# SyncE's first loads in another order, the second pack of constants in two ranges on SyncE, and other places for the steps of every engine

**Trace summary.** One profiled execution on the slowest core, in us unless ns is written; L12 is line 12 of the kernel. 1 busy time (PEld: TensorE's weight loads), 2 busy tenths in 40 slices (PEclk: granted clock), 3 DMA queues, 4 the chain that ended last, 5 costly groups with the idle time before them and its releaser, 6 DMA issues.

```text
span 152.8 us, 2622 instructions; the slowest of 8 cores (147.9 to 152.8 us)
## 1 busy us (share of the span) xinstructions
PE 124.7 (82%) x793; PEld 67.4 (44%) x793; DVE 102.8 (67%) x280; ACT 91.0 (60%) x168; POOL 89.3 (58%) x92
## 2 busy tenths in 40 slices
PE   5768657847857558968699999997999999999992
PEld 1336233524435434424354444434445545545641
DVE  0086699868696988687637499885549656396532
ACT  3131567345699989889998774432355638348211
POOL 8814057433598758859798990622476747638300
PEclk9999975595555555599999999999999999999999
DMA  3962801256467000000049000039935000000004
GB/s 79 270 227 73 265 14 34 67 100 214 76 192 276 5 4 0 7 4 0 14 164 386 0 4 0 0 75 264 431 116 227 0 0 0 0 0 2 4 0 137
DMA packets 8447, 14.25 MB, mean 93 GB/s; under 512 B 1098, under 2 KB 6218, under 8 KB 7794
## 3 DMA queue, kind: packets, MB, share of 16 engines
q1 hardware_dynamic: 8146, 13.33, 27.9%
q10 hardware_dynamic: 288, 0.75, 1.7%
HBM read 12.64 MB, written 1.38 MB: 92 GB/s over the span
## 4 chain that ended last, share of the span: by engine, by line
PE 53%; DVE 20%; ACT 10%; issue 8%; DMA 3%; POOL 3%; ACTq 0%; DVEq 0%; POOLq 0%
PE bank L511 8%; PE bank L512 8%; PE bank L513 8%; PE bank L497 5%; DVE q_diag L938 3%; DMA pack_a_s<-in_pack_a 3%; PE bank L571 3%; ACT q_diag L712 3%; DVE row_max L964 3%; POOL silu_g L1107 3%; PE bank L494 3%; PE bank L493 3%; PE bank L492 3%; PE bank L533 2%; DVE xn L814 2%
## 5 line engine op out<-in xcount | busy, mean ns | idle before, releaser
L1107 POOL TENSOR_TENSOR silu_g<-silu,gate_b 128x512 f32<-128x512 f32 x32 | 40.4, 1279 | 23.8 <-ACT silu L765 16.3
L765 ACT ACTIVATE silu<-bank 128x512 f32<-128x512 f32 x34 | 20.1, 599 | 12.9 <-PE bank L513 9.9
L511 PE MATMUL bank<-x_h,w_h 128*128 128x512 f16 x68 | 26.4, 388 | 0.5 <-DVE gated_l L1026 0.4
L512 PE MATMUL bank<-x_h,w_l 128*128 128x512 f16 x68 | 26.0, 383 | 0.0
L513 PE MATMUL bank<-x_l,w_h 128*128 128x512 f16 x68 | 26.0, 383 | 0.0
L1090 POOL TENSOR_TENSOR probs_l<-probs,probs_h 128x512 f16<-128x512 f32 x16 | 18.2, 1154 | 7.5 <-ACT probs_h L725 7.4
L1017 DVE TENSOR_TENSOR bank<-silu_g,bank 128x512 f32<-128x512 f32 x22 | 15.1, 691 | 9.4 <-PE bank L513 6.5
L777 ACT ACTIVATE gated_h<-bank 128x512 fp32r<-128x512 f32 x22 | 12.9, 598 | 12.9 <-DVE bank L1017 12.8
L1026 DVE TENSOR_TENSOR gated_l<-bank,gated_h 128x512 fp32r<-128x512 f32 x22 | 14.9, 687 | 5.7 <-ACT gated_h L777 5.3
L1084 POOL TENSOR_TENSOR w_l<-gate_b,w_h 128x640 f16<-128x640 f32 (+2 forms) x8 | 10.0, 1266 | 6.5 <-ACT w_h L695 6.5
L571 PE MATMUL bank<-k_stack,q_diag 98*128 98x64 f16 x128 | 9.3, 240 | 4.7 <-DVE row_max L964 2.0
(11 more groups left out here) (132 smaller groups left out, 256.8 us busy)
## 6 DMA issues: line engine op xcount, KB each, us to landing
gate_b<-gate_scr SPq DMA_DIRECT2D x4, 1024.0 KB, 5.5
gate_b<-gate_scr SPq DMA_DIRECT2D x2, 768.0 KB, 7.7
w_s<-in_w2T SPq DMA_DIRECT2D x1, 1088.0 KB, 6.2
gate_b<-in_w1T SPq DMA_DIRECT2D x2, 320.0 KB, 4.2
gate_b<-in_w3T SPq DMA_DIRECT2D x2, 320.0 KB, 4.9
gate_b<-gate_scr SPq DMA_DIRECT2D x1, 512.0 KB, 5.5
out_dram<-x_s SPq DMA_DIRECT2D x4, 128.0 KB, 1.9
pack_b_s<-in_pack_b ACTq DMA_DIRECT2D x1, 478.0 KB, 6.8
```

Of the source, the lines that this page charges most:

```text
L511: pe.matmul(dst[:, :], hi[:, w, :], x2_h[:, at], start=True, stop=False)
L512: pe.matmul(dst[:, :], lo[:, w, :], x2_h[:, at], start=False, stop=False)
L765: act.activation(silu[n % 2][:, :], bank[h_bank(n, 0)][:, :], ACT.Silu).then_inc(f_silu, 1)
L1107: pool.tensor_tensor(silu_g[n % GATING][:, :], silu[n % 2][:, :], gate_b[:, e, :], ALU.mult).then_inc(f_sgate, 1)
```

**Starting point.**

| what | value |
|---|---|
| time, median of 3 runs | 154.92 us (154.10 to 155.55) |
| profiled execution: its own time / span of its slowest core | 154.56 us / 152.8 us |
| spans of the eight cores | 147.9 to 152.8 us |
| mean granted TensorE clock of the cores | 0.840 to 0.866 |
| busy share of the span: PE, DVE, ACT, POOL | 82%, 67%, 60%, 58% |
| chain that ended last, by engine | PE 53%, DVE 20%, ACT 10%, issue 8%, DMA 3%, POOL 3% |

**Computes.**

```python
def attention(q, k, v, mask):            # 16 heads of 8, 64 queries and 64 keys for each batch
    qp, kp, vp = q @ wq.T + bq, k @ wk.T + bk, v @ wv.T + bv
    s = q_heads @ k_heads / sqrt(8) - 10000 * (1 - mask)
    return softmax(s) @ v_heads
def ffn(x):                               # 16 routed experts, 4 for each token, and a shared one
    g = softmax over the top 4 of (x @ gate_w.T + expert_bias), 0 elsewhere
    return swiglu(x, sw1, sw2, sw3) + sum(g[:, e] * swiglu(x, w1[e], w2[e], w3[e]) for e in range(16))
x = x + tanh(g_xattn) * attention(layernorm(x), ctx, ctx, mask)     # x, ctx: (128, 64, 128)
x = x + tanh(g_ffn) * ffn(layernorm(x))
```

**Modification.** Pack B is no longer issued by ScalarE: SyncE issues it in two ranges, the first (wq3, bq3, head, tanh_in, wv, bv: 650 of its 956 columns) as its fifth load, the second (wq, wk, bq, bk, the router's constants) after the first weights, with a semaphore of its own. SyncE's loads were in the order ctx 0, x 0, mask, x 1, ctx 1, x 2, ctx 2, weights 0, and are now ctx 0, mask, x 0, ctx 1, pack B first range, x 1, x 2, weights 0, ctx 2, pack B second range. The other steps of the list have new places too, for every engine. The list whole is over a hundred lines; shown are its start on both sides and the two later places that are spoken of below.

```diff
-PACK_B = {"wq3": GROUPS * 96, "wv": DIM, "bq3": GROUPS, "head": GH, "tanh_in": 2, "bv": DIM, "ebias": EXPERTS,
-          "ids": EXPERTS, "gateT": EXPERTS, "wq": DIM, "wk": DIM, "bq": 1, "bk": 1}
+PACK_B = {"wq3": GROUPS * 96, "bq3": GROUPS, "head": GH, "tanh_in": 2, "wv": DIM, "bv": DIM, "wq": DIM, "wk": DIM,
+          "bq": 1, "bk": 1, "ebias": EXPERTS, "ids": EXPERTS, "gateT": EXPERTS}
+PACK_SPLIT = sum(PACK_B[n] for n in ("wq3", "bq3", "head", "tanh_in", "wv", "bv"))
...
-    ("ln1_stats", 0), ("k_fast", 0), ("ln1_scale", 0), ("v", 0), ("router", 0, 6), ("mask", 0), ("load_ctx", 0),
-    ("load_x", 0), ("load_mask", 0), ("ln1_stats", 1), ("ln1_stats", 2), ("v", 1), ("w_rest", 0), ("load_x", 1),
-    ("w_rest", 1), ("xT", 0), ("q_fast", 0), ("xT", 1), ("load_ctx", 1), ("w_high", 0), ("q_high", 1), ("load_x", 2),
-    ("load_ctx", 2), ("v_high", 0), ("v_rest", 0), ("k_high", 1), ("bias_v", 0), ("q_slow", 1), ("k_slow", 1),
-    ("scores", 0), ("w_high", 1), ("ln1_scale", 1), ("w_high", 2), ("k_slow", 2), ("scores", 1), ("xT", 2),
+    ("load_ctx", 0), ("load_mask", 0), ("ln1_stats", 0), ("load_x", 0), ("k_fast", 0), ("ln1_scale", 0), ("mask", 0),
+    ("ln1_stats", 1), ("ln1_stats", 2), ("v", 0), ("xT", 0), ("q_fast", 0), ("load_ctx", 1), ("bias_v", 0),
+    ("router", 0, 6), ("v", 1), ("xT", 1), ("v_high", 0), ("w_rest", 0), ("v_rest", 0), ("q_high", 1), ("q_slow", 1),
+    ("k_slow", 1), ("scores", 0), ("w_high", 0), ("load_pack", 0), ("load_x", 1), ("k_high", 1), ("k_slow", 2),
+    ("w_high", 1), ("scores", 1), ("v_high", 1), ("v_rest", 1), ("xT", 2), ("w_rest", 1), ("k_high", 2),
...
+    ("pv", 2), ("w_high", 2), ("q_stack", 1), ("pv", 3), ("p_rest", 3), ("x1", 0), ("exp", 0), ("k_stack", 1),
...
-    ("silu", 31), ("round", 29), ("hid", 33), ("silu", 32), ("y", 0), ("round", 30), ("down", 33), ("silu", 33),
+    ("remain", 26), ("silu", 24), ("down", 24), ("gating", 25), ("gating", 26), ("y", 0), ("up3", 27), ("round", 23),
...
+                if step == "load_pack":
+                    at, landed = ((slice(0, PACK_SPLIT), d_pack_b), (slice(PACK_SPLIT, pack_b.shape[1]), d_pack_c))[n]
+                    sp.dma_start(pack_b_s[:, at], pack_b[:, at]).then_inc(landed, 16)
...
                 if step == "q_slow":
                     pe.wait_ge(xT_c, n + 1)
+                    pe.wait_ge(d_pack_c, 16)
...
             act.dma_start(pack_a_s[:, :], pack_a).then_inc(d_pack_a, 16)
-            act.dma_start(pack_b_s[:, :], pack_b).then_inc(d_pack_b, 16)
```

More of the change, by code:

```diff
@@ L77 @@
[L77 to L126, removed]
@@ L127 @@
-    ("round", 18), ("remain", 18), ("remain", 19), ("up1", 27), ("remain", 20), ("down", 20), ("up1", 28),
-    ("hid", 21), ("down", 21), ("remain", 21), ("gating", 18), ("round", 19), ("gating", 19), ("hid", 22),
-    ("down", 22), ("hid", 23), ("remain", 22), ("gating", 20), ("down", 23), ("up3", 25), ("up1", 29), ("up3", 26),
-    ("gating", 21), ("round", 20), ("up1", 30), ("gating", 22), ("silu", 22), ("gating", 23), ("round", 21),
-    ("silu", 23), ("remain", 23), ("hid", 24), ("up3", 27), ("up1", 31), ("round", 22), ("hid", 25), ("remain", 24),
@@ L132 @@
-    ("gating", 24), ("gating", 25), ("silu", 24), ("round", 23), ("gating", 26), ("gating", 27), ("silu", 25),
-    ("up3", 28), ("remain", 25), ("silu", 26), ("down", 24), ("hid", 26), ("up3", 29), ("gating", 28), ("hid", 27),
-    ("up1", 32), ("down", 25), ("up3", 30), ("round", 24), ("remain", 26), ("silu", 27), ("remain", 27), ("hid", 28),
-    ("silu", 28), ("round", 25), ("remain", 28), ("hid", 29), ("down", 26), ("gating", 29), ("up1", 33),
-    ("down", 27), ("hid", 30), ("up3", 31), ("down", 28), ("up3", 32), ("remain", 29), ("round", 26), ("down", 29),
@@ L137 @@
-    ("down", 30), ("round", 27), ("hid", 31), ("silu", 29), ("round", 28), ("remain", 30), ("up3", 33),
-    ("gating", 30), ("down", 31), ("down", 32), ("gating", 31), ("silu", 30), ("hid", 32), ("gating", 32),
-    ("silu", 31), ("round", 29), ("hid", 33), ("silu", 32), ("y", 0), ("round", 30), ("down", 33), ("silu", 33),
-    ("out", 0), ("out", 1), ("y", 1),
+    ("load_ctx", 0), ("load_mask", 0), ("ln1_stats", 0), ("load_x", 0), ("k_fast", 0), ("ln1_scale", 0), ("mask", 0),
+    ("ln1_stats", 1), ("ln1_stats", 2), ("v", 0), ("xT", 0), ("q_fast", 0), ("load_ctx", 1), ("bias_v", 0),
@@ new lines @@
+    ("router", 0, 6), ("v", 1), ("xT", 1), ("v_high", 0), ("w_rest", 0), ("v_rest", 0), ("q_high", 1), ("q_slow", 1),
+    ("k_slow", 1), ("scores", 0), ("w_high", 0), ("load_pack", 0), ("load_x", 1), ("k_high", 1), ("k_slow", 2),
+    ("w_high", 1), ("scores", 1), ("v_high", 1), ("v_rest", 1), ("xT", 2), ("w_rest", 1), ("k_high", 2),
+    ("scores", 2), ("q_high", 2), ("scores", 3), ("ln1_scale", 1), ("q_slow", 2), ("load_x", 2), ("v", 2),
+    ("maxT", 0), ("p_rest", 0), ("load_w", 0), ("load_ctx", 2), ("st", 0), ("st", 1), ("v_sum", 0), ("p_rest", 1),
@@ new lines @@
+    ("v_sum", 1), ("scores", 4), ("scores", 5), ("p_rest", 2), ("st", 2), ("load_pack", 1), ("mask_out", 0),
+    ("load_w", 1), ("scores", 6), ("diag", 0), ("mask_in", 0), ("load_w", 2), ("max_out", 0), ("q_rest", 1),
+    ("ln1_scale", 2), ("scores", 7), ("st", 3), ("k_rest", 1), ("pv", 0), ("maxT", 1), ("max", 0), ("pv", 1),
+    ("pv", 2), ("w_high", 2), ("q_stack", 1), ("pv", 3), ("p_rest", 3), ("x1", 0), ("exp", 0), ("k_stack", 1),
+    ("max", 1), ("max_in", 0), ("max", 2), ("st", 4), ("max", 3), ("w_rest", 2), ("neg", 0), ("exp", 1), ("st", 5),
@@ new lines @@
+    ("x1", 1), ("scores", 8), ("st", 6), ("q_rest", 2), ("v_high", 2), ("p_rest", 4), ("p_rest", 5), ("k_rest", 2),
+    ("diag", 1), ("scores", 9), ("v_sum", 2), ("st", 7), ("p_rest", 6), ("max", 4), ("scores", 10), ("max", 5),
+    ("max", 6), ("exp", 2), ("exp", 3), ("p_rest", 7), ("max_out", 1), ("max", 7), ("diag", 2), ("pv", 4),
+    ("exp", 4), ("pick", 0), ("scores", 11), ("ones", 0), ("neg", 1), ("norm", 0), ("gate_terms", 0), ("norm", 1),
+    ("exp", 5), ("x1", 2), ("max", 8), ("ln2_stats", 0), ("exp", 6), ("pv", 5), ("max", 9), ("pv", 6), ("exp", 7),
@@ new lines @@
+    ("pv", 7), ("q_stack", 2), ("maxT", 2), ("max", 10), ("scores", 12), ("scores", 13), ("max", 11), ("norm", 2),
+    ("x2T", 0), ("neg", 2), ("x1", 3), ("scores", 14), ("diag", 3), ("st", 8), ("max_out", 2), ("ln2_scale", 0),
+    ("norm", 3), ("x2T", 1), ("ln2_stats", 1), ("max", 12), ("st", 9), ("k_stack", 2), ("x2_high", 0), ("max", 13),
+    ("ln2_scale", 1), ("v_rest", 2), ("p_rest", 8), ("x2_rest", 0), ("max_in", 1), ("max", 14), ("exp", 8),
+    ("x2_high", 1), ("scores", 15), ("logits", 0), ("st", 10), ("x2_rest", 1), ("up1", 0), ("p_rest", 9), ("pv", 8),
@@ new lines @@
+    ("p_rest", 10), ("st", 11), ("pv", 9), ("exp", 9), ("load_w", 3), ("w_high", 3), ("maxT", 3), ("max", 15),
+    ("up3", 0), ("exp", 10), ("silu", 0), ("max_out", 3), ("pv", 10), ("up1", 1), ("st", 12), ("st", 13),
+    ("w_rest", 3), ("x1", 4), ("st", 14), ("exp", 11), ("p_rest", 11), ("up1", 2), ("st", 15), ("gexp", 0),
+    ("exp", 12), ("max_in", 2), ("router", 0, 0), ("pv", 11), ("gateT", 0), ("up1", 3), ("neg", 3), ("max_in", 3),
+    ("p_rest", 12), ("router", 0, 1), ("exp", 13), ("spread", 0), ("w2_load", 0), ("exp", 14), ("p_rest", 13),
@@ new lines @@
+    ("exp", 15), ("pv", 12), ("gate_out", 0), ("pv", 13), ("router", 0, 2), ("down", 0), ("spread", 1),
+    ("router", 0, 3), ("spread", 2), ("router", 0, 4), ("pv", 14), ("silu", 1), ("spread_out", 0), ("norm", 4),
+    ("pv", 15), ("hid", 0), ("router", 0, 5), ("p_rest", 14), ("spread", 3), ("spread_out", 1), ("up1", 4),
+    ("silu", 2), ("spread_out", 2), ("router", 0, 7), ("norm", 5), ("silu", 3), ("x1", 5), ("p_rest", 15),
+    ("ln2_stats", 2), ("spread", 4), ("up1", 5), ("gating", 1), ("up3", 1), ("spread_out", 3), ("silu", 4),
@@ new lines @@
+    ("gating", 2), ("gating", 3), ("gate_store", 0), ("up3", 2), ("x1", 6), ("norm", 6), ("spread", 5), ("up1", 6),
+    ("up3", 3), ("x2T", 2), ("gate_load", 0), ("spread", 6), ("up1", 7), ("down", 1), ("up3", 4), ("norm", 7),
+    ("x1", 7), ("spread_out", 4), ("x2T", 3), ("ln2_scale", 2), ("gate_load", 1), ("hid", 1), ("up1", 8), ("hid", 2),
+    ("gating", 4), ("up3", 5), ("spread", 7), ("down", 2), ("silu", 5), ("spread_out", 5), ("ln2_stats", 3),
+    ("up3", 6), ("logits", 1), ("x2_rest", 2), ("silu", 6), ("hid", 3), ("hid", 4), ("up1", 9), ("x2_high", 2),
@@ new lines @@
+    ("up1", 10), ("up3", 7), ("x2_rest", 3), ("w2_split", 0), ("ln2_scale", 3), ("up3", 8), ("hid", 5), ("up3", 9),
+    ("hid", 6), ("gating", 5), ("router", 1, 0), ("gating", 6), ("silu", 7), ("down", 3), ("router", 1, 1),
+    ("x2_high", 3), ("up3", 10), ("down", 4), ("router", 1, 2), ("down", 7), ("router", 1, 3), ("gating", 7),
+    ("up1", 11), ("hid", 7), ("gating", 8), ("up3", 11), ("up3", 12), ("gating", 9), ("spread_out", 6),
+    ("gating", 10), ("router", 1, 4), ("up1", 12), ("gating", 11), ("silu", 8), ("down", 5), ("up3", 13), ("hid", 8),
@@ new lines @@
```

(40 more changed lines are left out.)

**Effect.** Run time went down by 3.5%.

The changed kernel takes 149.63 us (149.30 to 150.62, 4 runs) against 154.94 us: a ratio of 0.965, 95% interval 0.960 to 0.971, so 3.5% or 5.3 us faster.

A forecast was written before the change was run, and what follows sets the result against it. The prediction took a serial path of short steps over four engines to bound the head, and TensorE from 110 us. Gains of 0.8 to 1.2 us plus perhaps 0.2: 154.9 less about 1.3, 153.6 us, range 151.6 to 155.6.

The forecast's parts named there:

- TensorE bounds the experts, so an earlier start is kept: From 110 us on TensorE is the bound, 19.85 of 20 us busy, so an earlier start stays to the end.
- The second value projection off the transpose's path gives 0.8 us: At the head, one value projection, not two, stands ahead of x's transpose, which starts 0.8 us earlier, at about 12.0.
- x lands some 0.8 us sooner and the keys' remainders end 0.4 us sooner: At the head, with pack B off ScalarE's queue, x comes some 0.8 us sooner, keys' remainders end perhaps 0.4 us sooner.
- Both ranges of pack B land ahead of their readers: At the head, pack B's halves come later than before, but still ahead of the steps that read them; no size given.
- The other moved steps give perhaps 0.2 us: Third weight cast and first half of the output scaling, moved into ScalarE's idle time, may give 0.2 us more.
- The strongest way to the other side, ScalarE between 42 and 60 us: Busy ScalarE meets moved steps in worse order; exponentials and second chunk's router late, costing 1.3 us: 156.2 us; no own chance.

**Why the prediction was right in direction and wrong in size.**

The main cause of the 5.3 us is the head of the kernel: with the new loads x's first part lands sooner, and the transpose no longer stands behind a second value projection. The new loads and the moved projection alone, all other steps at their old places, made the kernel before 2.3% faster (interval 1.3 to 3.3%), 3.6 us. The second cause, about 1.5 us, is the place of the split of w2 (the down projection's weights, each parted into a rounded part and the remainders) among the experts' steps.

**TensorE bounds the experts, so an earlier start is kept: right.** Before, TensorE was busy 19.85 of 20 us from 110 us on. With the loads and the value projection alone changed, the time from the first chunk's router gates to the last addition stayed 78.0 us, and the last addition of the slowest core came 3.0 us sooner (150.31 to 147.33).

**The second value projection off the transpose's path gives 0.8 us: right, as far as it was measured.** Moved alone it gave 0.6%, 0.9 us (interval 0.3 to 1.5). On core 0, where x came at the same moment in both, the transpose started at 12.00 instead of 12.85 us. On five of the other cores before, the two projections together took 1.13 us and not 2.04, so there was less to gain there.

**x lands some 0.8 us sooner and the keys' remainders end 0.4 us sooner: this is the step that failed first.** The cause was named, its size was not read from anything. On the slowest core x's statistics started at 5.46 instead of 8.20 us, 2.7 us sooner, and the keys' remainders at 6.87 instead of 9.21. The new loads alone gave 1.5% (interval 0.9 to 2.1%), 2.3 us, where 0.4 had been put down. From issue to landing the first load of x took 5.2 to 7.0 us on the eight cores before and 3.2 to 3.9 us in the changed kernel, although it was issued 0.44 us later. Two things were missed. First, the keys come sooner too. The forecast gave the keys' remainders half of what it gave x; on this core ScalarE's last cast of the keys, which the last remainder needs, ended at 10.01 us before. But pack A and the context, which the keys are made of, landed sooner as well, and that cast ended at 8.06 us. Second, the slowest core sets the time: x's statistics started at 6.4 to 8.2 us on the eight cores before and at 4.9 to 5.5 us after, so the latest gained more than the median core (7.4 to 5.3). The transfers issued in the first 2 us, before (core 0) and after (core 7): KB each, us from issue to landing.

```profile
pack_b_s<-in_pack_b ACTq DMA_DIRECT2D x1, 478.0 KB, 6.8
pack_a_s<-in_pack_a ACTq DMA_DIRECT2D x1, 258.0 KB, 5.0
ctx_s<-in_ctxT SPq DMA_DIRECT2D x1, 128.0 KB, 4.8
x_s<-in_x SPq DMA_DIRECT2D x1, 128.0 KB, 7.0
```

```profile
pack_a_s<-in_pack_a ACTq DMA_DIRECT2D x1, 258.0 KB, 4.2
ctx_s<-in_ctxT SPq DMA_DIRECT2D x1, 128.0 KB, 4.0
x_s<-in_x SPq DMA_DIRECT2D x1, 128.0 KB, 3.8
```

The load of x is the plainest witness: 7.0 us with pack B issued 0.03 us ahead of it on the other queue, 3.8 us with pack B issued 0.97 us behind it on its own. (The mask went from 6.7 to 4.0 us, but it now also stands ahead of x in the queue.) That pack B is what held x up is argued from these rows; no run moved it alone. On this the Trainium skill, page "DMA: Bandwidth & Descriptors", section "Queues, rings and completion order", says that each DMA engine takes turns between the queues that have work, a packet at a time; the rows agree in direction.

**Both ranges of pack B land ahead of their readers: not quite.** On the slowest core the first range took 7.0 us from its issue at 2.60 and the first value projection waited for it until 9.66, although its bank had been freed at 6.87 + 1.69 = 8.56. On three of the eight cores, this one among them, about 1 us of the head's gain was left there (an estimate from these ends).

**The other moved steps give perhaps 0.2 us: wrong.** This is the second step that failed. The forecast looked at the third weight cast and the first output scaling and passed over the split of w2. In the trace of before TensorE waited 1.2 us for VectorE's remainders of w2; the last piece of them took 1.75 us beside a GpSimd operation, where it takes 0.68 us in the changed kernel. In the changed kernel that wait is gone, and from the gates to the last addition it takes 76.3 us instead of 78.0. With only the first two pieces of the split put back in the changed kernel the stretch was 77.8 to 77.9 us and the kernel took 151.20 us, so all other moved steps of the experts together gave 0.1 to 0.2 us. The same move made alone in the kernel before gained nothing (ratio 1.003, interval 0.996 to 1.010; stretch 78.4 us).

**The strongest way to the other side, ScalarE between 42 and 60 us: did not come.** It was busy 16.16 us there instead of 17.35, and from the first scores of the exponentials to the gates the slowest core took 37.6 us (32.39 to 69.99) against 37.7 (34.61 to 72.31).

The sum in hindsight: 2.3% of 155 us is 3.6 us for the head, and 1.5 to 1.7 us for the experts, 5.1 to 5.3 us together. The fit is closer than the head's interval, 2.1 to 5.1 us, would warrant. The direction was read rightly; the largest term, the loads, had been put at a sixth of what it measured.

**What to carry to other kernels.**

Price a load by what is in flight on the other queues when it is issued, on the slowest core and not on the median one, and follow each in-order engine from it: work that needs nothing of the load waits behind work that does. On a stretch where TensorE is nearly saturated, its few listed waits are where the gain lies, so read them all, even where the change seems to lie elsewhere. A moved step pays only if the engine that takes it has a gap at its new place; and look at what GpSimd does at that moment, as a VectorE step of 0.55 us took 1.12 us at the wrong one.

**What the hardware showed that was not expected.**

Tiny VectorE operations took up to six times their duration when they fell beside a long GpSimd one. Negating the row maxima of the first quarter took 0.18 and 0.19 us on core 0 before, with GpSimd idle; on the changed kernel's core 7 the first took 0.86 us and ended when GpSimd's cast remainder did, and in the second quarter both took over a microsecond:

```profile
30.36 0.18 DVE L970 TENSOR_SCALAR neg_max<-row_max 128x32 f16<-128x32 f32 x1
30.57 0.19 DVE L972 SCALAR_TENSOR_TENSOR neg_max<-row_max,neg_max 128x32 f16<-128x32 f32 x1
```

```profile
24.90 2.75 POOL L1089 TENSOR_TENSOR w_l<-gate_b,w_h 128x640 f16<-128x640 f32 x2
...
26.83 0.86 DVE L975 TENSOR_SCALAR neg_max<-row_max 128x32 f16<-128x32 f32 x1
...
37.28 2.27 POOL L1095 TENSOR_TENSOR probs_l<-probs,probs_h 128x512 f16<-128x512 f32 x2 [1.01 <-ACT probs_h L730]
37.41 1.06 DVE L975 TENSOR_SCALAR neg_max<-row_max 128x32 f16<-128x32 f32 x1
38.51 1.09 DVE L977 SCALAR_TENSOR_TENSOR neg_max<-row_max,neg_max 128x32 f16<-128x32 f32 x1
```

The Trainium skill, page "SBUF — State Buffer", section "Who interferes with whom", says that VectorE and GpSimd share a pair of ports, that a VectorE instruction with two inputs in SBUF contends with GpSimd's reads, and that against one in a two-port mode whoever issues first holds the pair for the whole instruction while the other is fully blocked. The rows agree: each of the three slowed operations ended within 0.1 us of a GpSimd operation that was running. The reductions of the scores, which read PSUM, where TensorE writes, and not the working memory SBUF, kept their 0.7 us beside the same GpSimd work.

What this costs at the small operations was not measured. In the experts it shows at TensorE. The last piece of the w2 remainders (128x512) took 1.75 us beside GpSimd's gating product before, and TensorE waited 1.16 us for it; it took 0.68 us where it started first. With the first two pieces put back in the changed kernel it took 1.79 us, and the stretch behind the gates grew by 1.5 us. With the two pieces moved ahead in the kernel before it took 0.68 us, but the first piece took 1.12 us instead of 0.55. So a good part of what the place of this split is worth is whether VectorE or GpSimd starts first. No run held all places and moved GpSimd's operation alone, so this part is read from the traces and not shown by an edit.
